# A graph kernel's scatter and last summation: smaller clears and loads of x, messages ahead of ranks on TensorE, and a deeper last stage

## The chip, the cores and the metric

One core of one Trainium2 chip runs the kernel. The metric is the device time of one execution in microseconds. Engines are called as the profile calls them: PE (TensorE), DVE (VectorE), ACT (ScalarE), POOL (GpSimd) and SP (SyncE, which here only issues DMAs).

## What is computed

A graph layer over 12,500 nodes and 212,500 edges, then a feed-forward layer over the half of the nodes with the highest scores. Everything is float32 with 256 channels.

```python
def reference(x, src, dst, edge_weight, ...):
    xn = layernorm(x)
    h = xn @ W                                   # 12500 x 256
    msgs = h[dst] * edge_weight[:, None]         # 212500 x 256
    x = x + segment_sum(msgs, src) + bias
    xn = layernorm(x)
    weights = xn @ wr + br                       # a score for each node
    sel = top_k(weights, 6250)[:6249]
    y = (gelu(xn[sel] @ w1 + b1) @ w2 + b2) * weights[sel]
    return x + xn + scatter(y, sel)
```

The edges come sorted by `dst`, so the rows of `h` that 1024 successive edges need lie in a window of 128 rows. Their targets `src` are in no order.

## The kernel before

The nodes are 98 tiles (`NT`) of 128 rows. `x` is kept in SBUF as `base` and all sums are added to it there. Four stages follow each other, with a barrier between them: `prepare` (lists of edges), `spread` (messages, scattered to their tiles), `finish` (the last part's sums, the second layer norm, the scores), then `choose` and `ffn`, which the change leaves alone.

**spread.** The edges are taken in 104 steps of 2048; 26 steps are a part (k = 0 to 3), and a step has four batches (`bt` 0 to 3) of 512 edges. Batches 0 and 1 use window 0 of the step (g = 0), batches 2 and 3 window 1. In a batch:

- PE makes ranks (`ranks`, L848 to L852): the place of each message among those of its tile, from a running count per tile, `before_sum`, that ACT copies back from PSUM (L909) for the next batch.
- PE makes messages (`message`, L866): `pick`, a 0/1 matrix that DVE makes (L716) from a loaded list `rel`, times the window of `h`. ACT scales them into `msg` (L928).
- DVE turns ranks into addresses `put_row` (L770, L773, L778).
- POOL writes each message block of 128 rows with an indirect DMA (L995, 16 in a step) into `space`, a buffer in HBM with 768 rows for each tile: 640 in its main area and 128 beyond for the tiles that get the most. There are two such buffers, used by turns.

In parts 1 to 3 the same engines also sum what the part before has scattered. SP loads the 640 rows of a tile (`held_rows`), DVE makes a 0/1 matrix `hot` from the tags in them (L728), PE multiplies (`aggregate`, L876, five matrices of 128x256) and DVE adds to `base` (L738). In part 0 they instead normalise the tiles of `x` and make `h`, two tiles in two batches (L274, L300, L311). DVE's order within a batch puts `make_pick` of the next run between the halves of `place`: whatever `pick` waits for, the addresses of the next batch wait for too.

Rows of `space` that no message fills must be zero. Each tile gets at least `FLOOR` rows in each part, so only those from `FLOOR` on are cleared, by DMAs that ACT issues at the end of a step (`clear_space`, L335), seven or fourteen tiles at a time. POOL may not go beyond row `FLOOR` before these have landed; it waits for them at the start of step 8. The counts are tested at the end of the stage, and a slower general path exists for inputs that fail; neither kernel takes it with these inputs.

`x` arrives over SP's queue: 4 tiles in `prepare`, then 4, 8, 50, 31 and 1 tiles at the start of `spread` (L693 to L698), ahead of SP's loads of `window` and `rel` for step 1. DVE waits for all of them in step 1.

**finish.** 112 items: 14 pairs of overflow areas, then the 98 tiles. SP loads an item's rows four ahead (L1102), DVE makes its matrix (`make_hot`, L1317), PE multiplies (L1135), DVE adds (`add_up`, L1326). Matrices and PSUM results have two buffers. After each group of four tiles DVE does statistics (L1233, L1237), the scores of an earlier group (`dots`, L1251: four fused multiply-and-sum instructions with `wr`) and reciprocal and shift (L1243, L1244); ACT makes the root and the normalised rows `xn` (L1146, L1155) and stores them (L1159), and POOL adds them to `base` (L1192).

The order on each engine is written out by hand; nothing is reordered afterwards.

## Time and profile before

| what | us |
|---|---|
| median of 3 runs (3061.46 to 3076.09) | 3075.62 |
| the profiled execution | 3052.89 |
| its span | 3051.1 |
| POOL's first and last scatter, start | 60.7 and 2291.8 |
| first and last product of the last stage, start | 2310.9 and 2643.0 |
| choose and ffn | 2655 to 3051 |

| engine | PE | weight loads | DVE | ACT | POOL |
|---|---|---|---|---|---|
| busy us | 2561.8 | 2073.8 | 1886.9 | 1102.2 | 1844.2 |
| share of the span | 84% | 68% | 62% | 36% | 60% |

Busy shares are averages over stages with different limits. For POOL only the time of its instructions counts as busy, not what its sequencer does between them. The engine named behind an arrow, as in `<-DMA rel`, is the one that ended the wait. A DMA's row shows the queue that issued it and how long the issue took, not the transfer.

### The profile page before, as it was taken

The numbers are of one execution on the slowest core, as the hardware profiler recorded it, in microseconds if no ns is written. First come the engines' busy times: TensorE is split into PE (matmuls) and PEld (weight loads), VectorE is DVE, ScalarE is ACT, GpSimd is POOL, SyncE is SP. The second block draws the span as 40 slices with busy tenths as digits, with TensorE's granted clock in tenths as the row PEclk, the third lists the DMA queues.
The fourth block names the chain that finished last, engine by engine and source line by source line (L and its number), as shares of the span: only waits on it lengthen the run. The fifth ranks groups of instructions, "written<-read, shape, count | busy, mean of one in ns | idle before, by whom it ended". The sixth has DMA issues, their size and how long they took to land. (4 is left out here: it accounts for less than half of the span.)

```text
span 3051.1 us, 51225 instructions
## 1 busy us (share of the span) xinstructions
PE 2561.8 (84%) x12659; PEld 2073.8 (68%) x12659; DVE 1886.9 (62%) x4298; ACT 1102.2 (36%) x3300; POOL 1844.2 (60%) x1823
## 2 busy tenths in 40 slices
PE   4466688878999899899999989999975787529997
PEld 3355566656888688688877778887764666428997
DVE  3355566655777566577766667676654666676664
ACT  2344455543444344344443434343330111112221
POOL 2355677776777677777777777777770111153443
PEclk8778899988999999999999999999998889759999
DMA  5888687889899997799888788898866777641222
GB/s 165 268 264 271 201 261 249 262 234 292 275 290 282 272 281 257 248 290 285 285 277 266 239 263 281 285 281 276 270 219 203 242 240 248 206 143 32 46 41 38
DMA packets 316440, 711.55 MB, mean 233 GB/s; under 512 B 45163, under 2 KB 158716, under 8 KB 316042
## 3 DMA queue, kind: packets, MB, share of 16 engines
q1 hardware_dynamic: 170170, 395.36, 44.6%
q0 software_dynamic: 89264, 231.89, 22.3%
q10 hardware_dynamic: 56917, 83.27, 8.5%
q8 instruction: 36, 0.59, 0.1%
q14 instruction: 53, 0.43, 0.0%
HBM read 378.97 MB, written 331.38 MB: 233 GB/s over the span
## 5 line engine op out<-in xcount | busy, mean ns | idle before, releaser
L995 POOL DMA_INDIRECT space<-msg,put_row x1664 | 1615.9, 971 | 669.8 <-issue 420.7
L866 PE MATMUL msg_ps<-window,pick 128*128 128x256 f32 x3328 | 828.5, 392 | 0.0
L928 ACT ACTIVATE msg<-msg_ps,cur 128x256 f32<-128x256 f32 x1664 | 675.0, 473 | 107.7 <-PE msg_ps L866 102.6
L876 PE MATMUL agg_ps<-held_rows,hot 128*128 128x256 f32 x2940 | 693.0, 382 | 23.8 <-DVE base L738 23.8
L866 PEld LDWEIGHTS msg_ps<-window,pick 128*128 128x128 f32 x3328 | 611.5, 194 | 68.2
L876 PEld LDWEIGHTS agg_ps<-held_rows,hot 128*128 128x128 f32 x2940 | 561.0, 191 | 109.5 <-DVE base L738 24.3
L716 DVE TENSOR_TENSOR pick<-rel,known_ps 128x1024 f32<-128x1024 bf16 x208 | 253.3, 1218 | 324.9 <-DMA rel<-rel_rows 322.1
L1135 PE MATMUL last_agg_ps<-held_rows,last_hot 128*128 128x256 f32 x1036 | 266.9, 421 | 101.6 <-DVE last_hot L1317 101.6
L1135 PEld LDWEIGHTS last_agg_ps<-held_rows,last_hot 128*128 128x128 f32 x1036 | 216.1, 212 | 152.4 <-DVE last_hot L1317 116.9
L909 ACT ACTIVATE before_sum<-rank_ps 128x98 fp32r<-128x98 f32 x416 | 104.2, 251 | 542.1 <-PE rank_ps L852 535.3
L848 PE MATMUL rank_ps<-before_sum,first_row_r 128*128 128x490 f32 x416 | 239.5, 576 | 65.1 <-DVE home L710 63.9
L770 DVE TENSOR_TENSOR found<-rank_ps,home 128x392 f32<-128x392 f32 x416 | 233.4, 561 | 97.0 <-ACT before_sum L909 96.3
L778 DVE SCALAR_TENSOR_TENSOR put_row<-edges,rank 128x4 int32<-128x4 f32 x416 | 67.2, 161 | 334.0 <-DMA space<-msg,put_row 316.0
L311 PE MATMUL agg_ps<-held_rows 128*128 128x256 f32 x376 | 123.1, 484 | 166.6 <-ACT held_rows L283 166.4
L852 PE MATMUL rank_ps<-home,ones_bf 128*128 128x392 bf16 (+3 forms) x1664 | 254.9, 276 | 0.0
L728 DVE TENSOR_TENSOR hot<-held_rows,known_ps 128x640 f32<-128x640 f32 x294 | 239.5, 815 | 15.3 <-DMA held_rows<-space 9.3
L710 DVE TENSOR_TENSOR home<-edges,known_ps 128x392 bf16<-128x392 f32 x416 | 232.2, 558 | 22.5 <-issue 15.1
L1192 POOL TENSOR_TENSOR base<-base,xn 128x1024 f32<-128x1024 f32 (+1 forms) x25 | 58.0, 2321 | 303.0 <-ACT xn L1155 303.0
L773 DVE TENSOR_REDUCE rank<-found 128x4 f32<-128x392 f32 x416 | 231.8, 557 | 7.2
L852 PEld LDWEIGHTS rank_ps<-home,ones_bf 128*128 128x128 bf16 x1664 | 169.3, 102 | 76.2 <-issue 8.6
L311 PEld LDWEIGHTS agg_ps<-held_rows 128*128 128x128 f32 x376 | 85.5, 239 | 198.6 <-ACT held_rows L283 184.9
L923 ACT ACTIVATE msg<-cur 128x4 f32<-128x4 f32 x416 | 85.7, 206 | 343.7 <-DMA space<-msg,put_row 342.7
(195 smaller groups left out, 2327.8 us busy)
## 6 DMA issues: line engine op xcount, KB each, us to landing
held_rows<-space SPq DMA_DIRECT2D x392, 642.5 KB, 5.1
rel<-rel_rows SPq DMA_DIRECT2D x208, 256.0 KB
space<-zero ACTq DMA_DIRECT2D x11, 3598.0 KB, 20.0
window<-h_rows SPq DMA_DIRECT2D x208, 128.0 KB
space<-msg,put_row POOLq DMA_INDIRECT x1664
space<-zero ACTq DMA_DIRECT2D x14, 1799.0 KB
out<-base SPq DMA_DIRECT2D x1, 12416.0 KB
xn_rows<-xn ACTq DMA_DIRECT2D x24, 512.0 KB, 2.9
```

The lines of the kernel that those rows point to most:

```text
L710: vec.tensor_tensor(home[:, bt % 2, :, :], own.unsqueeze(2).to_broadcast([P, BATCH, NT]), row_known.unsqueeze(1).to_broadcast([P, BATCH, N ...
L716: vec.tensor_tensor(pick[:, g, :], rel[:, g, :], col_known.to_broadcast([P, RUN_EDGES]), ALU.is_equal).then_inc(pick_ready, 1)
L728: vec.tensor_tensor(hot[:, ring % 2, :, :] if main else extra_hot[:], tags.unsqueeze(2).to_broadcast([P, m, P]), tag_known.unsqueeze(1).to ...
L770: multiplied = st.mark(vec.tensor_tensor(found[:], rank_ps[bt % 2][:, 0:BATCH, :], home[:, bt % 2, :, :], ALU.mult))
L773: summed = st.mark(vec.tensor_reduce(rank[:], found[:], op=ALU.add, axis=AX.X))
L848: t_.matmul(out[:], lhsT=kit.first_row_r[:], rhs=before_sum[:].unsqueeze(1).to_broadcast([P, BATCH + 1, NT]), start=True, stop=False, skip ...
L852: last = t_.matmul(out[:, i + 1:BATCH + 1, :], lhsT=kit.ones_b[:], rhs=own[:, i:i + 1, :].to_broadcast([P, BATCH - i, NT]), start=False, s ...
L866: last = t_.matmul(msg_ps[half][:, i, :], lhsT=pick[:, g, e0:e0 + P], rhs=window[:, g, :], start=True, stop=True)
L876: last = t_.matmul(agg_ps[ring % 2][:, 0, :], lhsT=hot[:, ring % 2, m, :], rhs=data[:, m, 0:D], start=(m == 0), stop=(m == MAIN - 1))
L928: last = act.activation(msg[:, bt, kk, 0:D], msg_ps[half][:, i, :], ACT.Copy, scale=cur[:, g, WGT, k0 + kk:k0 + kk + 1])
L995: pool.indirect_dma_start(out=space[k % 2], out_offset=bass.IndirectOffsetOnAxis(ap=put_row[:, bt, kk:kk + 1], axis=0), in_=msg[:, bt, kk, ...
L1135: last = t_.matmul(agg_ps[i % 2][:, 0 if n < NT else m, :], lhsT=hot[:, i % 2, m, :], rhs=data[:, m, 0:D], start=(m == 0 or n >= NT), stop ...
```

## The change

1. **Clearing.** `FLOOR` goes from 384 to 416 rows, so 224 rows of a tile are cleared instead of 256, from 112 partitions instead of 128, in descriptors of 2056 bytes as before. For the first buffer the pieces are 10 tiles at a time in steps 0 to 8 and 8 in step 9, instead of 14 tiles in steps 0 to 6. POOL's wait moves from the start of step 8 to the start of step 10. For the second buffer 8 tiles follow in each of steps 11 to 22 (before: 7 in each of 9 to 22), and 2 in step 23.
2. **x.** The 50 and 31 tiles leave SP's queue. ACT issues 24 at the end of step 0, 26 at the end of step 1 and 31 + 1 at the end of step 9, each behind that step's clear. DVE waits for them in step 1 (batch 3), step 9 (batch 0) and step 10 (batch 3).
3. **PE's order in a batch** becomes messages, ranks, sums.
4. **finish.** Six row buffers instead of four, four matrices and four PSUM results instead of two; `make_hot` runs two items ahead of `add_up`; the known tags that it compares with lie in PSUM; reciprocal and shift of a group move behind the second item of the next group; the scores become a multiplication on POOL and one sum on DVE; ACT no longer waits for the scores.

```diff
-FLOOR = 3 * P
+FLOOR = 416
...
 def clear_space(engine, kit, which, h, n, first, count, cleared=None):
-    rows = count // P
+    rows = 2 if count > P else 1
+    parts = count // rows
...
# spread, SP: no longer issued here
-            for t0, t1 in ((4 * EARLY + 8, NT - LISTS), (NT - LISTS, NT - 1)):
-                sp.dma_start(base[:, t0:t1, :], kit.x[t0 * P:t1 * P, :].rearrange("(t p) d -> p t d", p=P)
-                             ).then_inc(kit.x_loaded[3], 16)
...
# spread, DVE
+                    if j == 9 and bt == 0:
+                        dve.wait_ge(kit.x_loaded[4], 16)
...
                     if j == 1 and bt == 3:
-                        dve.wait_ge(kit.x_loaded[3], 16 * 3)
+                        dve.wait_ge(kit.x_loaded[3], 16)
+                    if j == 10 and bt == 3:
+                        dve.wait_ge(kit.x_loaded[5], 32)
...
# spread, PE
                 for bt in range(GROUPS_A_STEP):
+                    message(q, bt)
                     if not (k == PARTS - 1 and j == 25 and bt == 3):
                         ranks(q if bt < 3 else q + 1, (bt + 1) % 4)
-                    message(q, bt)
                     for item in items_back(k, j, q, bt, 1):
                         aggregate(*item)
...
# spread, ACT, end of a step
-                if k == 0 and j < 7:
-                    clear_space(act, kit, 0, 14 * q, 14, FLOOR, 2 * P)
-                if k == 0 and j == 7:
+                if k == 0 and j < 9:
+                    clear_space(act, kit, 0, 10 * q, 10, FLOOR, MAIN * P - FLOOR)
+                if k == 0 and j == 9:
+                    clear_space(act, kit, 0, 90, NT - 90, FLOOR, MAIN * P - FLOOR)
                     clear_space(act, kit, 0, kit.extra0[0], EXTRA, MAIN * P, P)
...
+                if k == 0 and j in (0, 1, 9):
+                    n = {0: 0, 1: 1, 9: 2}[j]
+                    t0, t1 = ((16, 40), (40, NT - LISTS), (NT - LISTS, NT - 1))[n]
+                    act.dma_start(base[:, t0:t1, :], kit.x[t0 * P:t1 * P, :].rearrange("(t p) d -> p t d", p=P)
+                                  ).then_inc(kit.x_loaded[3 + n], 16)
...
# spread, POOL
-                if k == 0 and j == 8:
-                    pool.wait_ge(kit.space_cleared[0], 16 * 8)
+                if k == 0 and j == 10:
+                    pool.wait_ge(kit.space_cleared[0], 16 * 11)
...
# finish, ACT
-                wait_if(act, dotted, g - 1)
                 wait_if(act, base_ready, g - 1)
...
# finish, POOL
                     pool.wait_ge(xn_ready, g + 1)
+                    wait_if(pool, dotted, g)
+                    nc.gpsimd.tensor_tensor(junk[:, 0:n, :], xn[:, g % 2, 0:n, :], kit.wr_sb[:].unsqueeze(1).to_broadcast([P, n, D]),
+                                            ALU.mult).then_inc(multiplied, 1)
...
# finish, DVE
             def dots(st, g):
-                dve.wait_ge(xn_ready, g + 1)
-                for t in range(n):
-                    last = vec.tensor_tensor_reduce(out=junk[:, t, :], in0=xn[:, g % 2, t, :], in1=kit.wr_sb[:], scale=1.0,
-                                                    scalar=0.0, op0=ALU.mult, op1=ALU.add, accum_out=wcur[:, t:t + 1])
+                dve.wait_ge(multiplied, g + 1)
+                st.wait(vec.tensor_reduce(wcur[:, 0:n], junk[:, 0:n, :], op=ALU.add, axis=AX.X))
...
+                def item(i):
+                    if i + AHEAD < len(order):
+                        make_hot(i + AHEAD)
+                    add_up(i)
...
                 for g in range(ALL + 1):
                     for i in range(BEFORE + TG * g, BEFORE + min(TG * g + TG, NT)):
-                        make_hot(i)
-                        add_up(i - 1)
...
+                        item(i)
+                        if g > 0 and i == BEFORE + TG * g + 1:
+                            shifts(fast, g - 1)
...
                     if g > 1:
                         dots(fast, g - 2)
-                    if g > 0:
-                        shifts(fast, g - 1)
+                    if g < ALL:
+                        statistics(fast, g, BEFORE + min(TG * g + TG, NT))
```

PE's order in one batch of part 1, before (L848 to L852 are the ranks of the next batch, L866 the messages of this one, L876 the sum for a tile):

```order
L848 MATMUL rank_ps<-before_sum,first_row_r 128x490 [waits row_ready,sum_ready,home_ready]
L850 MATMUL rank_ps<-home,before 128x392
L852 MATMUL rank_ps<-home,ones_bf 128x392
L852 MATMUL rank_ps<-home,ones_bf 128x294
L852 MATMUL rank_ps<-home,ones_bf 128x196
L852 MATMUL rank_ps<-home,ones_bf 128x98
L866 MATMUL msg_ps<-window,pick 128x256 [waits msg_copied]
L866 MATMUL msg_ps<-window,pick 128x256
L866 MATMUL msg_ps<-window,pick 128x256 [waits msg_copied]
L866 MATMUL msg_ps<-window,pick 128x256
L876 MATMUL agg_ps<-held_rows,hot 128x256 [waits added,hot_made]
L876 MATMUL agg_ps<-held_rows,hot 128x256 x4
```

The same batch with the change (all its lines have moved down by one):

```order
L867 MATMUL msg_ps<-window,pick 128x256 [waits msg_copied]
L867 MATMUL msg_ps<-window,pick 128x256
L867 MATMUL msg_ps<-window,pick 128x256 [waits msg_copied]
L867 MATMUL msg_ps<-window,pick 128x256
L849 MATMUL rank_ps<-before_sum,first_row_r 128x490 [waits row_ready,sum_ready,home_ready]
L851 MATMUL rank_ps<-home,before 128x392
L853 MATMUL rank_ps<-home,ones_bf 128x392
L853 MATMUL rank_ps<-home,ones_bf 128x294
L853 MATMUL rank_ps<-home,ones_bf 128x196
L853 MATMUL rank_ps<-home,ones_bf 128x98
L877 MATMUL agg_ps<-held_rows,hot 128x256 [waits added,hot_made]
L877 MATMUL agg_ps<-held_rows,hot 128x256 x4
```

The four message products now come first; the ranks, which ACT's running count and DVE's addresses wait for, stand behind them.

DVE's order in the last stage around the end of a group, before: matrix and addition of the fourth item, statistics, the fused score instructions (L1251), reciprocal and shift, then the next group's first matrix:

```order
L1317 TENSOR_TENSOR last_hot<-held_rows,tag_row 128x640 [waits last_agg_done,last_rows_loaded1]
L1326 TENSOR_TENSOR base<-last_agg_ps,base 128x256 [waits last_added,last_agg_done]
L1233 BN_STATS stats<-base 128x6 [waits last_added]
L1233 BN_STATS stats<-base 128x6 x3
L1237 BN_AGGR mv<-stats 128x2 [waits xn_ready,finish_dve_step]
L1237 BN_AGGR mv<-stats 128x2 x3
L1251 ISA junk,wcur<-xn,wr_sb 128x256 [waits xn_ready]
...
L1255 TENSOR_SCALAR wts<-wcur,br_sb 128x4 [waits finish_dve_step]
L1243 RECIPROCAL std<-std 128x4 [waits std1_ready]
L1244 SCALAR_TENSOR_TENSOR shift<-mv,std 128x4 [waits finish_dve_step]
L1317 TENSOR_TENSOR last_hot<-held_rows,tag_row 128x640 [waits last_agg_done,last_rows_loaded2]
```

With the change, from the reciprocal and shift of the group before, through this group's third and fourth items, to the statistics:

```order
L1263 RECIPROCAL std<-std 128x4 [waits std1_ready]
L1264 SCALAR_TENSOR_TENSOR shift<-mv,std 128x4 [waits finish_dve_step]
L1337 TENSOR_TENSOR last_hot<-held_rows,last_tag_ps 128x640 [waits last_agg_done,last_rows_loaded2]
L1346 TENSOR_TENSOR base<-last_agg_ps,base 128x256 [waits last_added,last_agg_done]
L1337 TENSOR_TENSOR last_hot<-held_rows,last_tag_ps 128x640 [waits last_agg_done,last_rows_loaded3]
L1346 TENSOR_TENSOR base<-last_agg_ps,base 128x256 [waits last_added,last_agg_done]
L1270 TENSOR_REDUCE wcur<-junk 128x4 [waits last_multiplied]
L1272 TENSOR_SCALAR wts<-wcur,br_sb 128x4 [waits finish_dve_step]
L1253 BN_STATS stats<-base 128x6 [waits last_added]
L1253 BN_STATS stats<-base 128x6 x3
L1257 BN_AGGR mv<-stats 128x2 [waits xn_ready,finish_dve_step]
L1257 BN_AGGR mv<-stats 128x2 x3
```

Each matrix (L1337) is now that of two items later than the addition (L1346) behind it, the score is one sum (L1270) that waits for POOL, and the statistics of a group follow its own last addition.

## Rows read from the trace of the kernel before

**Rows 1.** Windows, L995 alone: us, busy us (instructions), clock, DMA share, GB/s.

```profile
60.70:111.60 50.90, 15.79 (x16) 0.66 0.89 295
111.60:316.10 204.50, 108.71 (x112) 0.83 0.85 264
316.10:724.30 408.20, 310.70 (x320) 0.89 0.80 245
724.30:1068.50 344.20, 248.59 (x256) 0.97 0.93 285
1068.50:2292.80 1224.30, 932.15 (x960) 0.98 0.85 268
```

**Rows 2.** Timeline of step 0: start, us, engine, line, what [idle before].

```profile
55.61 25.07 SPq L696 DMA_DIRECT2D base<-in_x  x2
...
93.40 0.43 SPq L660 DMA_DIRECT2D rel<-rel_rows  x1
...
99.80 1.22 DVE L716 TENSOR_TENSOR pick<-rel,known_ps 128x1024 f32<-128x1024 bf16 x1 [32.94 <-DMA rel<-rel_rows]
```

**Rows 3.** Timeline of step 3.

```profile
163.29 0.40 ACTq L335 DMA_DIRECT2D space<-zero  x1
...
170.96 1.13 SPq L660 DMA_DIRECT2D rel<-rel_rows  x1
...
181.94 1.22 DVE L716 TENSOR_TENSOR pick<-rel,known_ps 128x1024 f32<-128x1024 bf16 x1 [8.19 <-DMA rel<-rel_rows]
```

**Rows 4.** Timeline where step 8 begins on POOL.

```profile
293.38 0.39 ACTq L335 DMA_DIRECT2D space<-zero  x1
...
316.12 0.97 POOL L995 DMA_INDIRECT space<-msg,put_row  x1 [20.15 <-DMA space<-zero]
```

**Rows 5.** DMA issues: form, count, KB each, median us to landing.

```profile
space<-zero ACTq DMA_DIRECT2D x11, 3598.0 KB, 20.0
held_rows<-space SPq DMA_DIRECT2D x392, 642.5 KB, 5.1
```

**Rows 6.** Timeline of one batch in part 1.

```profile
893.01 0.58 PE L848 MATMUL rank_ps<-before_sum,first_row_r 128*128 128x490 f32 x1
...
894.03 1.96 PE L866 MATMUL msg_ps<-window,pick 128*128 128x256 f32 x8
...
895.16 1.70 ACT L928 ACTIVATE msg<-msg_ps,cur 128x256 f32<-128x256 f32 x4 [0.58 <-PE msg_ps L866]
...
897.80 0.58 PE L848 MATMUL rank_ps<-before_sum,first_row_r 128*128 128x490 f32 x1
```

**Rows 7.** Windows: us, busy PE PEld DVE ACT POOL (count), clock, DMA share, GB/s.

```profile
2330.00:2655.00 325.00, 250.94 (x980) 205.56 (x980) 206.56 (x666) 58.30 (x123) 58.03 (x25) 0.89 0.72 235
2345.00:2358.00 13.00, 11.44 (x53) 9.47 (x52) 8.63 (x20) 2.37 (x5) 2.36 (x1) 1.00 0.91 299
2656.00:2690.00 34.00, 5.92 (x21) 5.05 (x21) 28.84 (x141) 0.00 (x0) 12.72 (x4) 0.50 1.06 369
```

**Rows 8.** Timeline of the last stage: additions, end of a group, next group.

```profile
2337.26 0.42 DVE L1326 TENSOR_TENSOR base<-last_agg_ps,base 128x256 f32<-128x256 f32 x1 [1.01 <-PE last_agg_ps L1135]
...
2339.42 0.42 DVE L1326 TENSOR_TENSOR base<-last_agg_ps,base 128x256 f32<-128x256 f32 x1 [1.01 <-PE last_agg_ps L1135]
...
2449.22 1.39 DVE L1233 BATCH_NORM_STATS2 stats<-base 128x6 f32<-128x256 f32 x4
...
2450.94 0.40 DVE L1251 CUSTOM_DVE_ANT_0 junk<-xn,wr_sb 128x256 f32<-128x256 f32 x1
...
2452.84 0.82 DVE L1317 TENSOR_TENSOR last_hot<-held_rows,tag_row 128x640 f32<-128x640 f32 x1
...
2453.72 10.59 PE L1135 MATMUL last_agg_ps<-held_rows,last_hot 128*128 128x256 f32 x40 [2.72 <-DVE last_hot L1317]
```

**Rows 9.** Timeline at the end of the last stage.

```profile
2647.05 2.58 POOL L1192 TENSOR_TENSOR base<-base,xn 128x1024 f32<-128x1024 f32 x1 [6.25 <-ACT xn L1155]
2647.35 2.55 DVE L1251 CUSTOM_DVE_ANT_0 junk<-xn,wr_sb 128x256 f32<-128x256 f32 x1
```

More of the change, by code:

```diff
@@ L584, in steps @@
                     body(0, 1, 1)
[L585 removed]
+                    with engine.Fori(2, 9) as q:
                         body(0, 2, q)
[L587 removed]
+                    for j in (9, 10):
                         body(0, j, j)
[L589 to L590 removed]
+                    with engine.Fori(11, 23) as q:
+                        body(0, 11, q)
                     for j in (23, 24):
@@ L1012, in finish @@
     STEP_CH = STEP_RUNS * CH
+    RING, HELD = 4, 6
     with ExitStack() as c:
@@ L1040, in finish @@
         msg_ps = ps("any_msg_ps", [P, 2 * D])
-        rows_loaded = [sem(f"last_rows_loaded{i}") for i in range(4)]
+        rows_loaded = [sem(f"last_rows_loaded{i}") for i in range(HELD)]
+        tag_ready = sem("last_tag_ready")
+        multiplied = sem("last_multiplied")
         hot_ready = sem("last_hot_ready")
@@ L1070, in tiles_of, with held @@
             return TG if g < GROUPS else TAIL
+        def held(i):
+            return rows[:, i % HELD, :] if i % HELD < 4 else more_rows[:, i % HELD - 4, :]
         def flag_of(engine):
```

79 lines of the change are left out of this document (39 added, 40 removed).

## The prediction

> **What bounds the kernel now.** I began with the windows of POOL's scatters (L995). From 1068.5 us to the end, 960 of them take 1224.3 us [rows 1]: 1.275 us each, 20.4 us for the 16 of a step, though each shows only 0.97 us of busy time. PE needs less: from one batch's ranks to the next's is 897.80 - 893.01 = 4.79 us [rows 6], 19.2 us a step, and 20.0 where a pair of overflow areas adds two products of 0.43 us (a fifth of the 2.16 us below). So over parts 2 and 3 POOL paces all others, whatever PE's busy share says. 1664 scatters at 1.275 us are 2122 us; the stage takes 2232. The remaining 110 us are POOL's losses: 50.9 - 16 x 1.275 = 30.5 us in step 0, 204.5 - 142.8 = 61.7 in steps 1 to 7, none in steps 8 to 27, 344.2 - 326.4 = 17.8 in part 1, none after [rows 1].
>
> Then the timeline, for what causes them. **Step 0**: SP issues the 50 and 31 tiles of `x` at 55.61, and gets its load of `rel` for step 1 out only at 93.40; DVE's `pick` sits behind it for 32.94 us [rows 2], and by DVE's order the addresses of batch 3 sit behind `pick`. **Steps 1 to 6**: a clear is issued at 163.29, `rel` at 170.96, and `pick` starts only at 181.94 when it lands, after 8.19 us of waiting [rows 3]. The clear is 14 x 128 x 2056 bytes = 3.68 MB and takes 20.0 us [rows 5]. A load issued 7.7 us into it takes 11 us. **Step 8**: POOL stands for 20.15 us until the last clear, issued at 293.38, has landed [rows 4].
>
> **The last stage** I read from its windows and waits. It takes 325 us from 2330 [rows 7], of which some 10 are the tail behind the last product (2643.0 to 2655): 315 us for 98 tiles, 3.21 each. Undisturbed, a tile takes 2339.42 - 2337.26 = 2.16 us, of which DVE waits 1.01 for PE [rows 8]. At the end of a group it turns round: DVE does statistics and scores from 2449.22 to 2452.84 and then a matrix of 0.82 us, while PE has one item to do, so PE idles 2.72 us, and its next four items take 10.59 us instead of 8.66 [rows 8]. The mean granted clock of the stage is 0.89 [rows 7], so PE loses both the wait and part of its pace after it.
>
> **The change part by part.**
>
> *x off SP's queue.* `rel` for step 1 is then issued when its buffer is free, as in other steps. I leave 2 us of the 30.5: **28.5 us gained**. The cover is lost elsewhere: 24 tiles (3.15 MB) now stand behind the clear of step 0 and 26 (3.41 MB) behind that of step 1.
>
> *Clears.* A piece is 10 x 112 x 2056 bytes = 2.30 MB, 0.625 of before, so 12.5 us instead of 20.0. A `rel` load issued 7.7 us into it has under 5 us of it left to share with. Of the 61.7 us some 20 are the stand at step 8; the rest is 6.0 us for each of seven steps. I expect 2 us where 6.0 stood: 12 us in steps 4 to 9. In steps 1 to 3 clear and `x` together fill the queues for some 5.5 MB, 27 us at 20.0 us for 3.68 MB with a little back for reads, longer than a step; I give them 8 us each, the loss of before and some more: 24 us.
>
> *The wait for clears.* At the end of step 9 ACT issues 1.84 MB (10 us at the rate above) and the 3.68 MB of overflow areas (316.12 - 293.38 = 22.7 us [rows 4]), 32 us together. POOL is then 4 to 5 us behind ACT, or more if it has caught up: 27 us of standing where 20.15 were. The last 32 tiles of `x`, 4.1 MB behind them, land while POOL has a full step (20.4 us) of finished messages to scatter, and DVE's new wait in step 10 stands behind the addresses for one more batch; 2 us. Sum for steps 1 to 10: 24 + 12 + 27 + 2 = 65 against 61.7. Part 0 **gains 28.5 - 3.5 = 25 us**. From below: x and clears may fill the queues as badly as before, 0; from above, only the stand of 30 us is left of 92, 62.
>
> *Second buffer.* 1.84 MB in each of 12 steps against 1.84 in 14; these steps lose nothing now [rows 1]: 0. The 17.8 us of part 1 come with clears of overflow areas that stay: 0.
>
> *PE's order.* Messages come one set of ranks (894.03 - 893.01 = 1.02 us [rows 6]) earlier, ranks 1.7 us later. POOL's pitch doesn't depend on either. Does PE now wait for ACT? From the start of a batch's messages: 1.7 us messages, 1.0 ranks, then on ACT the running count and the tags (its copies began 1.13 us after the ranks and had waited 0.58 for messages, so 0.55) and 1.70 for four copies [rows 6], done at about 5.0; the second half of the next messages needs them at 4.79 + 0.86 = 5.65. It holds with 0.65 us to spare: 0. Freed earlier, `rel` may be loaded a microsecond earlier; that is within the 2 us above.
>
> *Last stage.* PE now has two items in hand, 4.3 us, when DVE turns to scores and statistics. DVE's group is 4 x (0.82 + 0.42) for matrices and additions, 2450.94 - 2449.22 = 1.72 for statistics [rows 8], the sum over 1024 elements, which I price by the slope between 256 elements in 0.42 us and 640 in 0.82 as 1.22 us, and about 0.6 for the small ones: 8.5 us. PE's group is 4 x 2.16 = 8.66. So neither holds the other much. DMA: a tile is 0.658 MB of rows [rows 5] and 128 x 1024 bytes of stored `xn`, 0.789 MB. The best stretch of this stage ran at 299 GB/s with four buffers, two or three of them in flight; the store of `out` ran at 369 [rows 7]. That bounds a tile between 2.64 and 2.14 us. With six buffers more is in flight, so I go nearer to the upper rate: 2.3 us. 98 x 2.3 = 225 us, **90 us gained** (56 to 103). The 14 pairs at the start take 19 us, 1.37 each, for about 1.05 of DVE work: **4 us gained**. The tail has POOL's multiplication in it instead of DVE's products: 0.
>
> Sum: 25 + 90 + 4 = 119 us. Own time 3052.89 - 119 = 2934. The median of the runs shown lies 22.7 us above the profiled one; 3075.62 - 119 = **2957 us**.
>
> **Two rules against rows.** The `rel` load of step 3 stood on SP's queue, the clear on ACT's, and still it took 11.0 us [rows 3]. The Trainium skill ("DMA: Bandwidth & Descriptors", Queues, rings and completion order) says that each DMA engine goes round its queues packet by packet and that SP and ACT have one each; by that `x` behind the clears would hardly hold `rel` and the time would be 2939. The row speaks against it, not for `x` but for clears; it is a rival below. The other: at 2647.35 DVE's fused score instruction, with two inputs in SBUF, took 2.55 us instead of 0.40 [rows 8], and ended just after POOL's addition, 2647.05 + 2.58 [rows 9]. The Trainium skill ("GPSIMD Engine Reference", Specifications) has it that POOL and DVE contend when DVE has two SBUF inputs; by it the doubled POOL work speaks against this change, 2998 as worked out below.
>
> **The rivals.**
> - *Forecast as above*, 0.45.
> - *DMA stays at 299 GB/s in the last stage*: 259 us, 34 more: 2991. For it: the rate of the best stretch; against: fewer loads in flight there. 0.13.
> - *POOL holds DVE.* POOL's group is two instructions like that addition. Only L1244 still has two SBUF inputs; by the order it comes two items (4.3 us) into a group, when POOL should be idle. If it is held once for 2.35 us, DVE's group is 8.5 + 2.35 = 10.9 against the 9.2 of 2.3 us a tile, 24 x 1.7 = 41: 2998. 0.08.
> - *Part 0 gains nothing*: the clears and `x` do not do what their size says, 2982. For it: the bytes of the first ten steps fall by only 3.2 MB. 0.12.
> - *x does not hold rel*: steps 1 to 3 lose 2 us each like the others, 18 less: 2939. 0.09.
> - *Both better*: a tile at 2.16 and 20 us more in part 0: 2923. 0.10.
> - *Slower.* PE waits for ACT's copies in each batch of parts 1 to 3, because they now start only behind the ranks. POOL leaves 5.10 - 5.00 = 0.1 us a batch; each 0.1 us beyond costs 312 x 0.1 = 31 us, and the 119 are gone at a wait of 0.1 + 0.38 = 0.48 us; that would need the 0.65 us of slack to be wrong by 1.1. At 0.55 us: 3098. 0.03.
>
> **How the numbers follow.** The time is that of the forecast. Its own range is 2935 to 2980. The range of 2905 to 3020 reaches over the rivals on the faster side of before, 2923 to 2998, and to both bounds together: part 0 at 0 with a tile at 2.64 is 3016, part 0 at 62 with 2.16 is 2907. The runs before spread over 15 us, so about 0.5% is what a measurement tells from no change. Faster by more than that 0.95, same 0.02 (all gains small at once), slower 0.03.
>
> **What would show it.** Right: POOL's first gap of some 30 us is gone; steps 4 to 9 at 21 to 23 us; one gap of 25 to 30 us before step 10; 20.4 us from then on; the last stage's tiles at 2.2 to 2.5 us, with DVE and PE waiting for `held_rows` in turn. Wrong: PE gaps before L867 in parts 1 to 3 ended by ACT; a stand of POOL in step 1 or 2 beyond 15 us; tiles at 2.7 us or more, or an L1264 much longer than 0.16 us.

## The result, and the profile after

The changed kernel takes 2962.03 us (median of 4 runs, 2956.81 to 2965.41) against 3073.89 (3061.46 to 3076.09) for the kernel before on the same chip: ratio 0.9643, 95% interval 0.9611 to 0.9674. The prediction said 2957. The total is 5 us from it, but it is not made of the terms that were predicted, as the rows below and the experiments show.

The profiled execution took 2965.41 us. From its page, the span and the engines' busy times:

```profile
span 2963.5 us, 50997 instructions
...
PE 2514.8 (85%) x12659; PEld 2043.0 (69%) x12659; DVE 1893.3 (64%) x4128; ACT 1054.9 (36%) x3300; POOL 1900.0 (64%) x1848
```

POOL's scatters, now L1005, by windows, as in [rows 1] (start and end, length, POOL busy with its count, granted clock, DMA share, GB/s). The row left out is that of steps 25 to 27, which lose nothing:

```profile
64.40:85.10 20.70, 15.79 (x16) 1.00 0.65 194
85.10:169.10 84.00, 46.58 (x48) 0.86 0.92 279
169.10:286.30 117.20, 77.60 (x80) 0.94 0.81 243
286.30:344.60 58.30, 15.51 (x16) 0.69 0.97 246
344.60:407.10 62.50, 46.59 (x48) 0.96 0.71 215
407.10:668.60 261.50, 186.30 (x192) 0.94 0.85 244
...
729.80:1075.00 345.20, 248.43 (x256) 0.97 0.95 285
1075.00:2299.20 1224.20, 931.81 (x960) 0.99 0.87 267
```

Take 1.275 us for each scatter off each window; what is left is loss. Step 0 (20.70) loses 0.3, where it lost 30.5. Steps 1 to 3 lose 84.0 - 61.2 = 22.8, steps 4 to 8 117.2 - 102.0 = 15.2, step 9 58.3 - 20.4 = 37.9, steps 10 to 12 1.3. Then comes what was not there before: steps 13 to 24 lose 261.5 - 244.8 = 16.7. Parts 1 to 3 are as in [rows 1], 345.2 and 1224.2 against 344.2 and 1224.3. The first scatter starts 3.8 us later than before (64.5), the last 6.1 us later (2297.9 against 2291.8). By these two executions the whole gain lies behind the last scatter.

What ends POOL's stand behind step 9 is not a clear. ACT in that stretch (start, duration, what ended the idle time before it):

```profile
307.16 1.02 ACTq L336 DMA_DIRECT2D space<-zero  x2
...
308.21 15.95 ACTq L956 DMA_DIRECT2D base<-in_x  x1
324.19 18.40 ACTq L959 DMA_DIRECT2D base<-in_x  x1
342.63 0.25 ACT L910 ACTIVATE before_sum<-rank_ps 128x98 fp32r<-128x98 f32 x1 [34.01 <-issue]
```

and POOL:

```profile
308.76 0.97 POOL L1005 DMA_INDIRECT space<-msg,put_row  x1 [0.30 <-issue]
344.61 0.97 POOL L1005 DMA_INDIRECT space<-msg,put_row  x1 [34.88 <-ACT msg L929]
```

Two DMA-issue instructions, for 31 tiles and one tile of `x`, hold ACT's own sequencer for 34 us, and with it `before_sum` and every message; POOL's wait is ended by ACT's `msg`, not by a clear. The next clears of this trace, from 380 to 470 us, are issued in 0.32 to 0.37 us each. The same could be read on SP before. The row of 25.07 us in [rows 2] is two issues, here apart (shortest, median and longest duration in ns, then the starts), and the issue of the last tile stands behind them:

```profile
L696 SPq DMA_DIRECT2D base<-in_x x2: 742/12515/24288, 55.6 to 56.4; - x2
...
80.72 11.30 SPq L698 DMA_DIRECT2D base<-in_x  x1
```

The 50 tiles were issued in 0.74 us; the 31 behind them took 24.29, and the one tile behind those 11.30.

The last stage, a window of 190 us as in [rows 7]:

```profile
2360.00:2550.00 190.00, 189.88 (x853) 159.60 (x852) 176.32 (x422) 51.08 (x108) 98.16 (x42) 1.00 0.98 347
```

PE is busy for 189.88 of 190 us at a granted clock of 1.00 (0.89 in [rows 7]), and DMA moves 347 GB/s. A tile takes (2554.6 - 2338.3) / 97 = 2.23 us, where it took 3.19. One group of four tiles in the timeline:

```profile
2451.86 9.09 PE L1153 MATMUL last_agg_ps<-held_rows,last_hot 128*128 128x256 f32 x40
...
2452.40 1.21 DVE L1270 TENSOR_REDUCE wcur<-junk 128x4 f32<-128x1024 f32 x1
...
2456.33 2.36 POOL L1212 TENSOR_TENSOR base<-base,xn 128x1024 f32<-128x1024 f32 x1
2456.35 4.19 PEld L1153 LDWEIGHTS last_agg_ps<-held_rows,last_hot 128*128 128x128 f32 x20 [0.41 <-DVE last_hot L1337]
...
2457.61 0.16 DVE L1263 RECIPROCAL std<-std 128x4 f32<-128x4 f32 x1
2457.81 0.90 DVE L1264 SCALAR_TENSOR_TENSOR shift<-mv,std 128x4 f32<-128x4 f32 x1
2458.63 0.81 DVE L1337 TENSOR_TENSOR last_hot<-more_rows,last_tag_ps 128x640 f32<-128x640 f32 x1
```

Of the 2.72 us for which PE stood while DVE turned round [rows 8] 0.41 are left. They show in the row of the weight loads; PE's modelled time runs across them, and its four items take 9.09 us instead of 8.66. The shift takes 0.90 us instead of 0.16: it ends when POOL's addition, 2456.33 + 2.36 = 2458.69, ends. It should cost nothing, since DVE still waits for PE in each group (8.2 us for 17 groups, 2380 to 2530 us); no run takes this hold away by itself. From 2340 to 2550 us no wait in the profile is ended by a load of rows: PE's own pace and DVE's turn set the 2.23 us, though DMA is busy for 98% of the window.

### The profile page after: what moved, and what is told of

Same layout as the page of the kernel before. It is cut to its first block and busy times, and to the rows that moved or that the text cites. A ratio compares the mean times of both kernels' runs of the same rounds, so it can differ in the third digit from the quotient of the medians.

```text
span 2963.5 us, 50997 instructions
## 1 busy us (share of the span) xinstructions
PE 2514.8 (85%) x12659; PEld 2043.0 (69%) x12659; DVE 1893.3 (64%) x4128; ACT 1054.9 (36%) x3300; POOL 1900.0 (64%) x1848
## 5 line engine op out<-in xcount | busy, mean ns | idle before, releaser
L1005 POOL DMA_INDIRECT space<-msg,put_row x1664 | 1615.2, 971 | 676.7 <-issue 420.4
L867 PE MATMUL msg_ps<-window,pick 128*128 128x256 f32 x3328 | 818.1, 390 | 142.1 <-ACT msg L929 128.9
L867 PEld LDWEIGHTS msg_ps<-window,pick 128*128 128x128 f32 x3328 | 638.0, 194 | 260.3 <-ACT msg L929 137.2
L877 PE MATMUL agg_ps<-held_rows,hot 128*128 128x256 f32 x2940 | 710.8, 388 | 29.1 <-DVE base L735 29.0
L929 ACT ACTIVATE msg<-msg_ps,cur 128x256 f32<-128x256 f32 x1664 | 648.9, 476 | 1.2 <-PE msg_ps L867 1.0
L877 PEld LDWEIGHTS agg_ps<-held_rows,hot 128*128 128x128 f32 x2940 | 538.5, 191 | 99.4 <-DVE base L735 24.2
L707 DVE TENSOR_TENSOR home<-edges,known_ps 128x392 bf16<-128x392 f32 x416 | 232.0, 558 | 30.5 <-issue 14.2
L311 PE MATMUL agg_ps<-held_rows 128*128 128x256 f32 x376 | 111.3, 447 | 101.1 <-ACT held_rows L283 101.1
L1153 PE MATMUL last_agg_ps<-held_rows,last_hot 128*128 128x256 f32 x700 | 162.2, 389 | 34.9 <-DVE last_hot L1337 34.8
L1644 POOL DMA_INDIRECT out<-base,to_row x49 | 78.8, 1609 | 162.0 <-DVE base L1707 150.7
L1153 PEld LDWEIGHTS last_agg_ps<-held_rows,last_hot 128*128 128x128 f32 x700 | 134.2, 194 | 61.1 <-DVE last_hot L1337 41.9
L1210 POOL TENSOR_TENSOR junk<-xn,wr_sb 128x1024 f32<-128x1024 f32 (+1 forms) x25 | 57.8, 2312 | 152.8 <-DVE wts L1272 96.8
```

The costliest lines, as they stand in the source:

```text
L707: vec.tensor_tensor(home[:, bt % 2, :, :], own.unsqueeze(2).to_broadcast([P, BATCH, NT]), row_known.unsqueeze(1).to_broadcast([P, BATCH, N ...
L867: last = t_.matmul(msg_ps[half][:, i, :], lhsT=pick[:, g, e0:e0 + P], rhs=window[:, g, :], start=True, stop=True)
L877: last = t_.matmul(agg_ps[ring % 2][:, 0, :], lhsT=hot[:, ring % 2, m, :], rhs=data[:, m, 0:D], start=(m == 0), stop=(m == MAIN - 1))
L929: last = act.activation(msg[:, bt, kk, 0:D], msg_ps[half][:, i, :], ACT.Copy, scale=cur[:, g, WGT, k0 + kk:k0 + kk + 1])
L1005: pool.indirect_dma_start(out=space[k % 2], out_offset=bass.IndirectOffsetOnAxis(ap=put_row[:, bt, kk:kk + 1], axis=0), in_=msg[:, bt, kk, ...
L1153: last = t_.matmul(agg_ps[i % RING][:, 0 if n < NT else m, :], lhsT=hot[:, i % RING, m, :], rhs=data[:, m, 0:D], start=(m == 0 or n >= NT) ...
```

## The experiments

Ratios are against the kernel before, run on the same chip as the experiment; its medians there were 3061 to 3063 us. The changed kernel once more gave 0.9644, so ratios of different chips can be laid side by side to within their intervals.

### Last stage alone, spread stage alone

```diff
 # last_only: the kernel before, with
-def finish(nc, kit):   # of before
+def finish(nc, kit):   # of the change
 # spread_only: the changed kernel, with finish of before
```

> The kernel before, with the changed last stage alone (the spread stage, its clears, its x and TensorE's order stay as before). Theory (read from the two traces): the last stage is worth 93 us by its tile pitch (3.19 to 2.23 us) and 3 us by its pairs, and gives 2 us back in the tail, 94 in all, against kernel before of 3074: 2980 us. Then the spread stage of the change must be worth some 18 us, although the two profiled executions show its end 6 us later. Rival: the spread stage of the change is worth nothing, as those two executions read, and the whole gain of 112 us is in the last stage: 2962 us.

> The changed kernel with the last stage of before (clears, x and TensorE's order as changed). Theory: the part 0 gains 30 us in step 0 and loses it again in steps 9 to 24, so the end of the spread stage is within 10 us of before: 3064 to 3080 us, and the last stage's tiles are back at 3.2 us. Rival, the prediction's own term: part 0 gains 25 us, 3049 us.

Measured: last stage alone 2970.49 us, 0.9690 (0.9670 to 0.9711), a gain of 95 us. Spread stage alone 3050.98, 0.9961 (0.9948 to 0.9973), a gain of 12 (8 to 16). Their product, 0.9652, is the whole change. So neither expectation's rival holds: the last stage does not carry all of it, and the spread stage does not give 25. The expected microseconds were reckoned from 3074; against 3063 the first theory's ratio of 2980, 0.969, is met. The second theory, a spread stage within 10 us of before, is missed narrowly.

But the two profiled executions had the spread stage end 6 us later. The trace of `last_only`, whose spread stage is that of before, shows why they mislead (scatters, L995, by windows that answer to [rows 1]):

```profile
60.80:111.90 51.10, 15.83 (x16) 0.67 0.88 295
111.90:320.90 209.00, 108.94 (x113) 0.82 0.85 258
320.90:734.90 414.00, 311.57 (x321) 0.89 0.80 240
734.90:1088.10 353.20, 249.25 (x257) 0.95 0.92 279
1088.10:2315.60 1227.50, 934.88 (x960) 0.98 0.87 268
```

The same instructions took 209.0 instead of 204.5, 414.0 instead of 408.2, 353.2 instead of 344.2 and 1227.5 instead of 1224.3: the last scatter started at 2314.3 instead of 2291.8. The profiled execution of before was the quickest of all of its runs on that chip (3052.89, the others 3061.46 to 3076.09). The profiled execution of `last_only` was the slowest of its five. So the 6 us that one pair of traces gives lie within a spread of some 20 between executions of the same code. More traces agree with the medians: six have the spread stage of the change (the changed kernel twice, `spread_only` and the three of the last stage below), with the last scatter at 2287.2 to 2297.9, 2291.7 in the mean; the two with that of before stand at 2291.8 and 2314.3.

### The changed kernel again

> The changed kernel once more, on the chip of the three runs below it, so that they can be held against it. Its first ratio to before was 0.9643 (0.9611 to 0.9674); the runs of its parts gave 0.969 for the last stage alone and 0.9961 for the spread stage alone, product 0.9652. Expected 0.965.

Measured 2952.02 us, 0.9644 (0.9619 to 0.9670). Its last scatter started at 2287.2, 10.7 us earlier than in the first trace, with the same losses in kind (36.5 us in step 9).

### TensorE's order

```diff
 # ranks_first, on the changed kernel; msg_first_only makes the opposite edit on the kernel before
-                    message(q, bt)
                     if not (k == PARTS - 1 and j == 25 and bt == 3):
                         ranks(q if bt < 3 else q + 1, (bt + 1) % 4)
+                    message(q, bt)
```

> The changed kernel with TensorE's order of before in a batch (ranks, messages, sums). Theory: in part 0's steps, where the sums are absent or few, TensorE waits for ScalarE's copy of the first messages (21 waits of L867 for L929, some 20 us, in the window 366 to 643 us, none before), and POOL loses 17 to 18 us in steps 13 to 24 that it did not lose before, and 4 us at the start. With the old order these go: 2940 us, first scatter back at about 60.7 us, steps 13 to 24 at 20.4 us each. Rival: the clears of the second buffer, not the order, cost these steps their time: no change, 2962 us, and the losses stay.

> The kernel before with TensorE's order changed alone (messages, ranks, sums). Theory from the run with the order put back in the changed kernel: the order moves rel's loads earlier (pick's waits for them in 380 to 640 us fell from 40.7 to 17.6 us by it) and makes TensorE wait for ScalarE's copies instead (19 us), and the two about cancel: ratio to before 0.997 to 1.003, the first scatter some 2 to 4 us later, and the losses of steps 1 to 6 some 2 us a step less than their 6.5 us. Rival, the prediction's: nothing at all changes in the steps. Rival: TensorE's waits cost in parts 1 to 3 too, ratio above 1.005.

Ranks first gave 2965.18, 0.9678 (0.9658 to 0.9698): not 20 us quicker but some 10 slower. The order alone on the kernel before gave 3045.86, 0.9944 (0.9924 to 0.9963): 17 us quicker (11 to 23). My theory after the traces, that the new order costs part 0 its 17 us, is refuted twice. So is its forecast for the order alone, that gain and cost cancel. PE's new waits for ACT are there, but I had not set against them what the order buys. In ranks_first, 380 to 640 us (waits: total, times, longest):

```profile
DVE pick L713 <- DMA rel<-rel_rows: 40.7, 11, 5.1
```

and in the changed kernel, same stretch:

```profile
PE msg_ps L867 <- ACT msg L929: 18.8, 25, 1.2
DVE pick L713 <- DMA rel<-rel_rows: 17.6, 11, 2.8
```

By the code SP's load of `rel` waits until the messages made from the run before it are done. With messages first that is one set of ranks sooner, the next load can go out sooner, and `pick` waits for it 23 us less; for that PE waits 19 us for ACT, in pieces of about 1 us. In steps 1 to 7 of the kernel before (111 to 316 us), where ranks come first:

```profile
DVE pick L716 <- DMA rel<-rel_rows: 63.3, 8, 10.2
```

with the order alone:

```profile
DVE pick L716 <- DMA rel<-rel_rows: 39.0, 8, 7.6
...
PE msg_ps L866 <- ACT msg L928: 11.7, 16, 0.8
```

Of these 24 us few reach POOL: steps 1 to 7 lose 57.2 us with the order alone, 61.7 and 66.2 in the two traces of before. The first scatter is 3 us later with the order alone (63.9 against 60.7 and 60.9). The last one starts at 2287.5 against 2291.8 and 2314.3; how the 17 us divide over the stage is not settled, since two executions of the old order differ by more than that. In the changed kernel the place is plainer: steps 13 to 24 lose 25.7 us in `ranks_first` and 13.3 to 22.8 in the six traces with messages first.

What is then left for clears and `x` alone: ranks_first against last_only, both with the old order and the new last stage, both on one chip, 2965.18 against 2970.49: 5 us, and the intervals of the two ratios overlap. Predicted were 25.

### x a step later

```diff
-                if k == 0 and j in (0, 1, 9):
+                if k == 0 and j in (0, 1, 10):
 # DVE's wait for it
-                    if j == 10 and bt == 3:
+                    if j == 11 and bt == 3:
```

> The changed kernel with the last 32 tiles of x loaded at the end of step 10 instead of step 9 (VectorE's wait for them moves on by a step too). Theory: in the changed kernel ScalarE stands for 34 us in step 10 because its own DMA-issue instructions for x took 15.95 and 18.40 us, and POOL's 35.9 us behind step 9 are that wait, not the wait for the clears; issued a step later, POOL waits for the clears alone, which landed at 337.4 us: the stand falls from 36 to some 28 us and the time to 2954 us, if the same stand of ScalarE a step later is covered by POOL's finished messages. Rival: the stand only moves on by a step, no change: 2962 us.

Measured 2947.39, 0.9622 (0.9602 to 0.9642), 7 us below the changed kernel by ratio, as the theory has it, but the intervals overlap, so the gain is not shown by the time alone. The trace settles what the stand was. It is 30.0 us where it was 35.9, and it is now ended by the clear:

```profile
338.86 0.97 POOL L1005 DMA_INDIRECT space<-msg,put_row  x1 [29.01 <-DMA space<-zero]
```

and ACT's issues, with the clears landed, are

```profile
345.81 0.41 ACTq L956 DMA_DIRECT2D base<-in_x  x1
346.25 10.36 ACTq L959 DMA_DIRECT2D base<-in_x  x1
...
356.79 0.25 ACT L910 ACTIVATE before_sum<-rank_ps 128x98 fp32r<-128x98 f32 x1 [9.90 <-issue]
```

The same 31 tiles are issued in 0.41 us when the clears have landed and in 15.95 right behind two clears; the small piece behind them waits in both cases. Most of the 10 us lie under POOL's backlog: steps 11 and 12 lose 3.2 us, where they lost nothing.

### The overflow clear apart, and x in two pieces

```diff
-                    clear_space(act, kit, 0, kit.extra0[0], EXTRA, MAIN * P, P)
+                    clear_space(act, kit, 0, kit.extra0[0], EXTRA, MAIN * P, P, kit.over_cleared)
...
-                    pool.wait_ge(kit.space_cleared[0], 16 * 11)
+                    pool.wait_ge(kit.space_cleared[0], 16 * 10)
+                if k == 0 and j == 11:
+                    pool.wait_ge(kit.over_cleared, 16)
...
 # x: tiles 66 to 81 at the end of step 10, 82 to 97 at the end of step 11
```

> The changed kernel with two edits: the overflow areas' clear has a semaphore of its own, for which POOL waits only ahead of step 11 (ahead of step 10 it waits for the tiles' clears alone), and the last 32 tiles of x are loaded in two pieces, at the end of steps 10 and 11. Theory: POOL's stand ahead of step 10 is made of ScalarE's 34 us in its DMA-issue instructions (x) and, behind that, of the overflow clear. Loading x later alone took the stand from 36 to 30 us. With the overflow clear taken off as well, POOL waits only for 1.84 MB issued at about 307 us (landed at 318), so a stand of some 10 us is left, and the smaller pieces of x leave ScalarE's queue room (10 us of waiting at the end of step 10 in the run with x later): 36 - 10 = 26 us less than the changed kernel, ratio 0.956. Rival: VectorE and TensorE are no faster than POOL in these steps, and the backlog of finished messages that a long stand builds up is what hides their losses in the steps behind it; then the losses of steps 11 to 24 (some 18 us now) grow, and less than 15 us is gained, ratio 0.960 or more.

Measured 2938.46, 0.9607 (0.9589 to 0.9625): 11 us below the changed kernel, where 26 were expected; the rival's bound of less than 15 holds, though not its reason. The stand of 36 us became two, of 11.8 and 10.5 us, the first ended by ACT, the second by the overflow clear, and steps 13 to 24 lose 17.9 us, where they lost 16.7. Shortening the stand did not make these losses grow as the rival had it; they have a source of their own, which the next two runs name. Smaller pieces did not free ACT altogether: behind 15 tiles, the issue of the one tile still took 11.43 us.

### The second buffer's clears taken out of steps 11 to 23

```diff
-                if k == 0 and j == 11:
-                    clear_space(act, kit, 1, (q - 11) * 8, 8, FLOOR, MAIN * P - FLOOR)
                 if k == 0 and j == 23:
-                    clear_space(act, kit, 1, 96, 2, FLOOR, MAIN * P - FLOOR)
+                    clear_space(act, kit, 1, 0, NT, FLOOR, MAIN * P - FLOOR)
```

> The changed kernel with the second buffer's main clears taken out of steps 11 to 23 and issued together at the end of step 23. What is read is steps 11 to 23 alone; behind them the kernel must be some 100 us slower, since 22.5 MB are then cleared while POOL waits. Theory: POOL's losses of 17 us in steps 13 to 24 come from loads of rel that stand behind these clears (VectorE waited 17.6 us for them in 380 to 640 us of the changed kernel, 40.7 us with ranks first); without clears the scatters of steps 11 to 22 go at 20.4 us a step, no loss, and the waits of pick for rel are gone. Rival: the losses come from the waits between ScalarE and TensorE (TensorE for L929: 18.8 us there); then 10 us or more of loss stay in these steps.

Measured 3013.15 us in its one run, of which only steps 11 to 22 are read:

```profile
364.50:609.25 244.75, 186.28 (x192) 1.00 0.54 170
```

244.75 / 192 = 1.275 us: no loss at all, and a granted clock of 1.00. `pick` never waits for `rel` there, while PE still waits for ACT (13.2 us for L929), so the rival is out: the clears cause these losses. In the kernel before they were issued too, and `pick` waited for `rel` even longer. From 360 to 610 us before, then in the changed kernel:

```profile
DVE pick L716 <- DMA rel<-rel_rows: 24.9, 12, 3.2
...
DVE pick L713 <- DMA rel<-rel_rows: 13.2, 8, 2.8
```

Yet [rows 1] shows no loss. The likely reason is that POOL had just stood for 20 us until the clears landed while the other engines ran on: its first scatter in step 8 came 25 us after its addresses were ready, and in steps 11 to 22 that distance was still 8 to 10. In the changed kernel ACT stood as well, and no such backlog was there: the same distance was 6 us in step 11 and 5 to 8 after it. The second trace of before fits: there the distance wore down to 6 us by step 16, and steps 8 to 24 lost 5 us. No run changes the backlog alone.

### Clears in halves

```diff
-                if k == 0 and j < 9:
-                    clear_space(act, kit, 0, 10 * q, 10, FLOOR, MAIN * P - FLOOR)
+                    if k == 0 and j < 9 and bt % 2 == 1:
+                        clear_space(act, kit, 0, 10 * q + 5 * (bt // 2), 5, FLOOR, MAIN * P - FLOOR)
+                    if k == 0 and j in (11, 12) and bt % 2 == 1:
+                        clear_space(act, kit, 1, (q - 11) * 8 + 4 * (bt // 2), 4, FLOOR, MAIN * P - FLOOR)
```

> The kernel with the overflow areas' clear on its own semaphore and the last x in two pieces (ratio 0.9607), and in steps 0 to 8 and 11 to 22 each clear issued in two halves, one behind batch 1 and one behind batch 3 of a step (5 and 5 tiles, 4 and 4 tiles). Theory: the losses of these steps come from loads of rel that queue behind a clear's bytes (steps 11 to 22 lost nothing once their clears were gone); half a clear stands in front of each of the two loads of a step, so neither waits long: losses of 3.5 us in steps 4 to 8 and some 17 us in steps 11 to 24 fall to half or less, 10 to 20 us less, ratio 0.955 to 0.958. Rival: the same bytes in the same time share the queues with the same loads; nothing changes, 0.961.

Measured 2900.00 us, 0.9465 (0.9450 to 0.9480): 43 us below the kernel that it was made from and 55 below the changed one. The mechanism was right and its worth much undersized. Scatters, L1008:

```profile
85.95:165.95 80.00, 46.54 (x48) 0.85 0.94 293
165.95:293.05 127.10, 93.13 (x96) 1.00 0.94 279
293.05:325.40 32.35, 15.52 (x16) 0.86 1.07 258
325.40:610.95 285.55, 217.31 (x224) 0.95 0.91 261
```

Steps 4 to 9 lose 127.1 - 122.4 = 4.7 us (the stand behind step 9), step 10 loses 12 (POOL's second stand, for the overflow clear), and steps 11 to 24 nothing. In the kernel that it was made from, steps 4 to 8 lost 16.4 us and steps 11 to 24 20.8. In 360 to 610 us `pick` waits for `rel` twice:

```profile
DVE pick L714 <- DMA rel<-rel_rows: 4.5, 2, 4.3
```

against 12.3 us, seven times, in the kernel that it was made from. The bytes are the same in the same steps; only how many stand in front of each load has changed. The distance from addresses to scatter grows from 6.4 us in step 13 to 12.3 in step 22, so the engines ahead of POOL are quicker than 20.4 us a step once little holds `rel`.

This kernel beats both. One reservation: the test of the counts covers the rows beyond `FLOOR` up to step 9 only. Now that the overflow areas' clear is waited for a step later, an input in which a tile passes 640 messages within step 10 would not be caught; for general use that test wants a term more. The halves themselves have nothing to do with it.

### The last stage taken apart

```diff
 # ahead1
-                BEFORE, AHEAD = EXTRA // 2, 2
+                BEFORE, AHEAD = EXTRA // 2, 1
 # held4
-    RING, HELD = 4, 6
+    RING, HELD = 4, 4
 # old_dots: the multiplication on POOL is gone, and on DVE
-                st.wait(vec.tensor_reduce(wcur[:, 0:n], junk[:, 0:n, :], op=ALU.add, axis=AX.X))
+                for t in range(n):
+                    last = vec.tensor_tensor_reduce(out=junk[:, t, :], in0=xn[:, g % 2, t, :], in1=kit.wr_sb[:], scale=1.0,
+                                                    scalar=0.0, op0=ALU.mult, op1=ALU.add, accum_out=wcur[:, t:t + 1])
```

> The changed kernel with VectorE only one matrix ahead in the last stage instead of two. Theory: the second item in hand is what covers VectorE's statistics and scores; with one item TensorE has 2.16 us of work while VectorE does 1.72 us of statistics, 1.2 us of sums, some small ones and the next matrix (0.82 us), so it waits about 2 us a group, 24 groups: 50 us and more of the 93 gained are gone, ratio 0.980, tiles at 2.75 us. Rival: the gain comes from the scores' products on POOL and from six row buffers, and the lead matters little: ratio under 0.970.

Measured 3019.25, 0.9860 (0.9845 to 0.9875): 66 us of the 95 are gone, more than expected; a tile takes 2.95 us. The two costs of [rows 8] come back together, the wait and the clock. Of the waits in 2380 to 2530 us:

```profile
PE last_agg_ps L1153 <- DVE last_hot L1337: 28.2, 13, 2.2
```

and the window:

```profile
2380.00:2530.00 150.00, 121.80 (x503) 100.60 (x501) 98.91 (x255) 29.43 (x63) 58.30 (x26) 0.93 0.80 267
```

and in the changed kernel the same window:

```profile
2380.00:2530.00 150.00, 149.91 (x673) 125.84 (x672) 140.07 (x338) 38.77 (x82) 79.39 (x34) 1.00 1.00 354
```

The wait is 28.2 us in 150, and the granted clock of the window is 0.93: 503 products take 121.80 us, 0.242 each, where the changed kernel's take 149.91 / 673 = 0.223.

> The changed kernel with four row buffers instead of six in the last stage. Theory: the stage now asks 342 to 347 GB/s, where the stage of before with four buffers had 299 at best; with four, a tile (0.789 MB) is held to about 2.64 us, 40 us slower, ratio 0.977, and TensorE waits for loads of held_rows. Rival: before, the loads were never asked for more than 299 GB/s, and four buffers are enough: no change, 0.964.

Measured 2980.10, 0.9731 (0.9716 to 0.9746): 27 us lost, a tile at 2.44 us. Four buffers do bind, less hard than I had it. The window, and of the waits in it the one for rows:

```profile
2380.00:2530.00 150.00, 136.00 (x608) 113.03 (x607) 123.35 (x310) 35.85 (x76) 72.50 (x32) 1.00 0.96 321
```

```profile
DVE last_hot L1336 <- DMA held_rows<-space: 24.8, 40, 1.3
```

321 GB/s came through with four buffers, where the stage of before had shown 299 at best because it asked for no more.

> The changed kernel with the scores back as VectorE's four fused instructions a group, and no multiplication on POOL. Theory: VectorE's work a group grows by 4 x 0.42 - 1.21 = 0.5 us, and POOL no longer holds its shift (0.90 instead of 0.16 us), so VectorE stays at 8 us where TensorE has 8.9: no more than 5 us either way, ratio 0.963 to 0.966, and the tail is some 2 us shorter. Rival: VectorE is nearly the bound in the changed stage, and the sum moved to POOL carries the gain: 20 us or more slower, ratio over 0.971.

Measured 2979.76, 0.9727 (0.9709 to 0.9744): 25 us lost, a tile at 2.51. The edit also brings back ACT's wait for the scores; no wait of ACT in 2380 to 2530 us is ended by them, so it is not what costs. The rival holds. The theory had counted DVE's work as if POOL let it alone. One group:

```profile
2448.09 2.36 POOL L1210 TENSOR_TENSOR base<-base,xn 128x1024 f32<-128x1024 f32 x1 [7.88 <-ACT xn L1173]
...
2449.25 1.48 DVE L1270 CUSTOM_DVE_ANT_0 junk<-xn,wr_sb 128x256 f32<-128x256 f32 x1
...
2453.68 0.79 DVE L1339 TENSOR_TENSOR last_hot<-more_rows,last_tag_ps 128x640 f32<-128x640 f32 x1
...
2454.52 4.59 PE L1153 MATMUL last_agg_ps<-more_rows,last_hot 128*128 128x256 f32 x20 [1.32 <-DVE last_hot L1339]
```

The first fused instruction takes 1.48 us instead of 0.42, until POOL's addition has ended. From it to the next matrix are 4.4 us, more than the 4.3 that PE has in hand. In the changed kernel this stretch is 2452.40 to 2455.51, 3.1 us.

## Why the prediction came out, and where it did not

**Bound by POOL's pitch of 1.275 us.** Right: each kernel here shows it wherever nothing waits.

**Step 0, 28.5 us gained.** Right: 30.2 of the 30.5 us are gone.

**Steps 1 to 3, 24 us lost.** Right: 22.8. **Steps 4 to 9, 12 us.** 15.2 for 4 to 8 and 3 for step 9's addresses, about 6 more.

**The stand before step 10, 27 us; after it 2.** The stand is 35.9, and the step failed by its mechanism: "POOL is then 4 to 5 us behind ACT" took ACT for free once it had issued. That the transfers of `x` land behind the clears was rightly counted, and so was their 32 us. What I left out is that issuing them takes 34 us of ACT's time, though SP's 25.07 us for two such issues stood in my own rows [rows 2]. Moving `x` a step on took 6 us off the stand and gave POOL a wait that the clears ended. The Trainium skill ("Perfetto Trace Analysis", What "DMA-bound" means) counts the issuing engine's sequencer among the things that a DMA-bound kernel can be bound by; this trace agrees, with 34.01 us of ACT.

**Second buffer, 0.** Wrong, and with the order the largest miss within the stage: 16.7 us in steps 13 to 24. I had read "these steps lose nothing now" as "these clears cost nothing". As far as the traces show, they were covered by the backlog of POOL's stand at step 8, and the change took that cover away. I had costed an edit at nothing without naming what hid it.

**PE's order, 0.** Wrong in size: 17 us gained (11 to 23). I had seen that `rel` may be loaded "a microsecond earlier" and had put it within the 2 us of other losses; but it is earlier in each step, and `pick` waited 63.3 us for `rel` in eight waits. The sign of the slower rival did appear: PE waits for ACT's copies in parts 2 and 3, 43.4 us in 33 waits. ACT itself waited there 82.3 us for POOL's scatters to free `msg`, so these waits do not show whether my 0.65 us of slack was right. POOL's pitch of 20.4 us a step hides them, as [rows 1] and the windows above show: the rival's place was real and its price was zero.

**Part 0 and the spread stage, 25 us gained.** Measured 12. With 17 for the order on the kernel before, or 10 on the changed one, clears with `x` are left with between -5 and +5. The gain of step 0 is given back by the stand and by steps 13 to 24.

**Last stage, 94 us gained.** Right in size: 95 (0.9690), with 2.23 us a tile for 2.3 and 3 us for the pairs. The choice between the two rates was right too: six buffers gave 347 GB/s. The reason for the 2.3 was not: it was taken from the DMA rate, with DVE and PE waiting for `held_rows` in turn as its sign. No such wait is in the trace; PE goes from item to item, and DVE's turn leaves 0.41 us a group. DMA kept up, which it did not with four buffers. That "neither holds the other much" was closer than I said: any one of the three parts undone costs 25 to 66 us, together 118 for a gain of 95, since each matters only while the others are there.

**The tail, 0.** It is 2 us longer (11.6 for 9.7), with the last two shifts at 1.76 and 1.46 us beside POOL's work.

**POOL holds DVE, the rival at 2998.** True as a mechanism (0.90 instead of 0.16 us, 0.74 a group for the 2.35 of the rival) and covered here. My "when POOL should be idle" was wrong: POOL's addition still runs when the shift comes. The hold stayed small because only a small instruction with two SBUF inputs falls beside POOL; with the fused scores left on DVE it was worth a good part of 25 us. The Trainium skill ("GPSIMD Engine Reference", Specifications) has DVE and POOL contend over two SBUF inputs; the rows agree on both sides, since L1337, whose tags lie in PSUM, takes 0.78 to 0.82 us in all its 94 rows between 2340 and 2556 us, beside POOL's instructions and without them.

**x does not hold rel, the rival at 2939.** Out: steps 1 to 3, with `x` behind the clears, lose 7.6 us each, steps 4 to 8, with clears alone, 3.0. Loads of `rel` on SP's queue are held by clears that went out ahead of them on ACT's: with no clears there is no loss, with halves nearly none. The Trainium skill ("DMA: Bandwidth & Descriptors", Queues, rings and completion order) also states that a DMA's completion is written only after every earlier write of the same DMA engine, across its queues; by that a load behind a clear can be late by the clear's writes, though another queue issued them. The runs agree with that in kind; none of them separates it from the sharing of bandwidth.

By the ratio the gain is 110 us where 119 were predicted. It came that near because the last stage, four fifths of the sum, was priced from rows, and by luck: a gain of 10 to 17 us from the order that I had not foreseen stood against a shortfall of 20 to 30 in clears and `x`.

## What to carry to other kernels

An edit may be costed at nothing only together with the thing that hides it: a stand of the bounding engine builds a backlog, and the steps behind it look free. A DMA behind other DMAs costs twice, the late landing and, on a filled queue, the issuing engine's own time. Small pieces spread over the step take away most of the first, and were worth more here (43 us) than all else in the stage; for the second the queue has to be let run down first. A few microseconds between two single traces are no evidence: run each part alone in rounds.

## What the runs showed of the hardware

- One issue instruction of 31 tiles of `x` held ACT for 0.41 us when the clears had landed and for 15.95 us right behind two clears; the one after it, of one tile, for 10.36 and 18.40 us. ACT did no other work in those 34 us but what ran into their first half microsecond.
- The last stage's loads and stores ran at 347 GB/s with six buffers (2360 to 2550 us) and 321 with four (2380 to 2530).
- DVE instructions with two inputs in SBUF ended with POOL's instruction beside them (0.90 for 0.16 us, 1.48 for 0.42); one with an input in PSUM took 0.78 to 0.82 us whether POOL ran or not.
- The granted clock was 1.00, the level of 2.4 GHz, where PE was busy for 189.88 of 190 us, and 0.93 in the mean where it stood for 2.2 us in every group of four tiles. With stands of 1.3 us a group, as in `old_dots`, it stayed at 1.00.
